# Global attention: weights block-transposed on VectorE, values summed on four 32-row groups, normalised behind the sums

**Profiler page.** One profiled execution on the slowest core, in us unless ns is written; L12 is line 12 of the kernel. 1 busy time (PEld: TensorE's weight loads), 2 busy tenths in 40 slices (PEclk: granted clock), 3 DMA queues, 4 the chain that ended last, 5 costly groups with the idle time before them and its releaser, 6 DMA issues. The chain is left out here.

```text
span 4501.1 us, 98228 instructions
## 1 busy us (share of the span) xinstructions
PE 4176.2 (93%) x35048; PEld 2719.8 (60%) x35048; DVE 4087.6 (91%) x5503; ACT 2794.1 (62%) x4035; POOL 2806.5 (62%) x4595
## 2 busy tenths in 40 slices
PE   5999999999879999999999999999999999999997
PEld 3555555555456666666666666666666666666664
DVE  5888888888779999999999999999999999999995
ACT  4666666666545666666666666666666666666663
POOL 3555555555456666667666766666666666666663
PEclk9999999999989999999999999999999999999998
DMA  1000000000010000100011000100001000001000
GB/s 54 3 6 5 3 3 5 5 3 3 17 36 17 16 16 20 36 19 16 15 31 28 15 17 15 32 27 17 17 19 38 17 16 17 19 18 36 16 16 14
DMA packets 173500, 81.29 MB, mean 18 GB/s; under 512 B 109120, under 2 KB 168512, under 8 KB 172224
## 3 DMA queue, kind: packets, MB, share of 16 engines
q1 hardware_dynamic: 173248, 78.08, 6.4%
HBM read 48.56 MB, written 16.91 MB: 15 GB/s over the span
## 5 line engine op out<-in xcount | busy, mean ns | idle before, releaser
L581 POOL TENSOR_TENSOR pn<-es,rden 128x1024 f32<-128x1024 f32 x192 | 366.3, 1908 | 694.0 <-DVE rden L912 694.0
L675 ACT ACTIVATE y<-ps 128x1024 f32<-128x1024 f32 x384 | 372.2, 1021 | 507.4 <-PE ps L1119 507.4
L565 POOL TENSOR_TENSOR t<-t,ardn 128x1024 f32<-128x1024 f32 x256 | 484.6, 1893 | 301.4 <-DVE ardn L797 301.4
L666 ACT ACTIVATE t<-ps,anm,srn 128x512 f32<-128x512 f32 x512 | 392.5, 770 | 274.8 <-DVE anm L806 274.8
L585 POOL TENSOR_TENSOR t<-t 128x1024 f32<-128x1024 f32 x192 | 454.4, 2367 | 88.3 <-DVE t L864 88.3
L864 DVE TENSOR_TENSOR t<-ps,tabl 128x512 f32<-128x512 f32 x768 | 490.5, 680 | 0.0
L862 DVE TENSOR_TENSOR t<-ps,tabl 128x1024 f32<-128x1024 f32 x384 | 466.8, 1216 | 16.6 <-ACT sq L691 13.4
L587 POOL TENSOR_TENSOR t<-t 128x1024 f32<-128x1024 f32 x192 | 452.7, 2358 | 2.4 <-DVE t L864 2.4
L966 DVE TENSOR_TENSOR qn<-t,rn 128x2048 f32<-128x2048 f32 x192 | 438.1, 2282 | 5.1 <-POOL rn L394 5.1
L922 DVE TENSOR_REDUCE ss<-sq 128x32 f32<-128x2048 f32 x192 | 436.6, 2274 | 0.0
L996 PEld LDWEIGHTS ps<-cst,qn 128*128 128x128 f32 x3072 | 350.0, 141 | 114.2 <-issue 58.4
(11 more groups left out here) (138 smaller groups left out, 8859.4 us busy)
## 6 DMA issues: line engine op xcount, KB each, us to landing
tokens_dram<-x SPq DMA_DIRECT2D x96, 128.0 KB
xs<-tokens_dram SPq DMA_DIRECT2D x192, 64.0 KB, 1.8
xw<-tokens_dram SPq DMA_DIRECT2D x192, 64.0 KB, 1.9
xsh<-x SPq DMA_DIRECT2D x48, 128.0 KB
xsh<-x SPq DMA_DIRECT2D x48, 127.0 KB
wm<-in_l_wqk SPq DMA_DIRECT2D x3, 1024.0 KB, 4.9
wv<-in_l_wv SPq DMA_DIRECT2D x6, 512.0 KB, 3.8
wo<-in_l_wo SPq DMA_DIRECT2D x6, 512.0 KB, 4.6
```

The lines of the kernel that those rows point to most:

```text
L565: nc.gpsimd.tensor_tensor(eA[:, v], eA[:, v], ardn[:, v].unsqueeze(2).to_broadcast([P, 2, SEQ]), ALU.mult).then_inc(a_pn, 1)
L666: e = act.activation(eA[:, j, h], bank(j % 2 * 2 + h), ACT.Exp, bias=anm[:, j, h:h + 1], scale=srn[:, a % 2, j, h:h + 1], accum_out=aden[: ...
```

**Old kernel.**

| | before |
|---|---|
| median of 3 runs, us | 4502.78 (4502.63 to 4504.4) |
| profiled execution, us | 4502.94 (span 4501.1) |
| busy, whole span | PE 93%, DVE 91%, ACT 62%, POOL 62% |
| POOL weights x reciprocals (L565), 128x1024, mean of one | 1893 ns, x256 |
| ACT exponentials (L666), 128x512, mean of one | 770 ns, x512 |
| DVE minimum's forerunner, the maximum (L801), mean of one | 1212 ns, x256 |
| PE scores (L1023) | 290.1 us busy in all |

**Task.**

```python
xn = _layernorm(x, axis=-1)
qkv = xn @ w_qkv                                  # 128 -> 3 x 1024
q, k, v = split_heads(...)                        # 16 heads x 512 tokens x 64
qn = q / maximum(norm(q), EPS); kn = k / maximum(norm(k), EPS)
scale = exp(minimum(logit_scale, MAX_LOG_SCALE))  # one per head
attn = softmax(einsum('bhid,bhjd->bhij', qn, kn) * scale, axis=-1)
out = einsum('bhij,bhjd->bhid', attn, v)
x + out @ w_out + b_out + six_layers(xn)
```

**Change tried.** The factor that scales each query and head is now multiplied into the queries, negated, by GpSimd, with the keys' factor in one operation; so the scores come out negated, their minimum is the bias of the exponential as it stands, and the multiplication of the maximum is gone. The weights are not normalised before they are transposed. VectorE transposes them in blocks of 32x32, SBUF to SBUF, four times a period; so the keys of a block of 128 lie on four groups of 32 partitions, and so do the values, of which the kernel keeps four copies of 32 rows each (written to DRAM and read back four times a period). The sums over keys are 128 matmuls of 32 rows, 64 weight columns and 128 moving columns a period; the four row groups collect in four PSUM banks, each for another 32 queries of every 128. The reciprocals of the sums are spread to 128x512 by GpSimd, transposed by TensorE, copied by ScalarE, and multiplied into the sums as VectorE reads them out of PSUM. Squares of queries and keys move from ScalarE to GpSimd, the copy of the transposed keys from VectorE to ScalarE.

The diff, cut to its core, its indentation reduced (the @@ lines name the engine):

```diff
+vA = qT[:].rearrange("p (v k) d -> p v k d", v=2)
+ones = pT[:].rearrange("p n h q -> p (n h q)")[:, SEQ:2 * SEQ]
+rdenA = pT[:].rearrange("p n h q -> p (n h q)")[:, 0:SEQ]
+rB = pn[:, SEQ:2 * SEQ]
+vrep = (y[:], wm[:, 2 * INNER:4 * INNER].rearrange("p (k d) -> p k d", k=SEQ // WIN))
...
@@ SyncE @@
+    def attend(b, first, last):
+        for a, i, has in periods(b, first, last):
+            v, c = a % 2, b * (PAIRS // 2) + a // 2
+            if has(0):
+                sp.wait_ge(a_vd[v], (c + 1) * 16)
+                past(sp, a_y, i - 1)
+                for g in range(NW):
+                    sp.dma_start(vrep[v][g * WIN:(g + 1) * WIN],
+                                 vd[a % PAIRS].rearrange("(k p) d -> p k d", p=WIN)).then_inc(a_vr[v], 16)
+            if has(2):
+                sp.wait_ge(a_vsb, i + 3)
+                sp.dma_start(vd[(a + 2) % PAIRS].rearrange("(k p) d -> p k d", p=P), vA[:, v]).then_inc(a_vd[v], 16)
...
@@ GpSimd @@
-                    pool.wait_ge(a_rd, t + 1)
-                    nc.gpsimd.tensor_tensor(eA[:, v], eA[:, v], ardn[:, v].unsqueeze(2).to_broadcast([P, 2, SEQ]),
-                                            ALU.mult).then_inc(a_pn, 1)
+            if has(-1):
+                n = i - 1
+                pool.wait_ge(a_rd, n + 1)
+                past(pool, a_rb, n)
+                nc.gpsimd.tensor_tensor(heads(rdenA, NU * 2), heads(ones, NU * 2),
+                                        ardn[:, (a - 1) % 2].rearrange("p u h -> p (u h)").unsqueeze(2)
+                                        .to_broadcast([P, NU * 2, DH]), ALU.mult).then_inc(a_rx, 1)
+            if has(2):
+                n, v = i + 2, a % 2
+                c = (a + 2) % PAIRS
+                pool.wait_ge(a_qk, (n + 1) * 2)
+                past(pool, a_ss, n)
+                groups = qkA[:, v].rearrange("p u c -> p (u c)")
+                nc.gpsimd.tensor_tensor(sqA, groups, groups, ALU.mult).then_inc(a_sq, 1)
+                pool.wait_ge(a_gs, n + 1)
+                newton(pool, a_rs, n, arn[:], ass[:], art[:])
+                root = arn[:].rearrange("p (u c) -> p u c", u=NU)[:, :, 0:2]
+                pool.wait_ge(a_rs, (n + 1) * RS_POOL)
+                nc.gpsimd.tensor_tensor(root, root, sc[:, 2 * c:2 * c + 2].unsqueeze(1).to_broadcast([P, NU, 2]),
+                                        ALU.mult).then_inc(a_sr, 1)
+                pool.wait_ge(a_sr, n + 1)
+                nc.gpsimd.tensor_tensor(heads(groups, NU * 4), heads(groups, NU * 4),
+                                        arn[:].unsqueeze(2).to_broadcast([P, NU * 4, DH]), ALU.mult).then_inc(a_kn, 1)
...
@@ ScalarE @@
+    def exponentials(a, n, j):
+        t = n * NU + j
+        act.wait_ge(a_mx, t + 1)
+        past(act, a_T, t - 3)
+        for h in range(2):
+            e = act.activation(eA[:, j, h], bank(j % 2 * 2 + h), ACT.Exp, bias=amx[:, j, h:h + 1], scale=-1.0,
+                               accum_out=aden[:, a % 2, j, h:h + 1])
+        e.then_inc(a_e, 1)
...
+            if has(-1):
+                exponentials(a - 1, i - 1, 3)
+            if has(2):
+                n = i + 2
+                past(act, a_tk, n - 1)
+                for half, src in enumerate((ps_q, ps_k)):
+                    act.wait_ge(a_p, n * 2 + half + 1)
+                    act.activation(qkA[:, a % 2, 2 * half:2 * half + 2].rearrange("p u c -> p (u c)"), src,
+                                   ACT.Copy).then_inc(a_qk, 1)
+            if has(0):
+                exponentials(a, i, 0)
+            if has(2):
+                n = i + 2
+                act.wait_ge(a_v, n + 1)
+                past(act, a_vd[a % 2], (b * (PAIRS // 2) + a // 2 + 1) * 16)
+                act.activation(vA[:, a % 2].rearrange("p k d -> p (k d)"), ps_v, ACT.Copy).then_inc(a_vsb, 1)
+            if has(-1):
+                n = i - 1
+                act.wait_ge(a_rb, n + 1)
+                past(act, a_ysb, n)
+                act.activation(rB, ps_w, ACT.Copy).then_inc(a_rB, 1)
+            if has(1):
+                act.wait_ge(a_tq, i + 2)
+                act.activation(qTA[:, (a + 1) % 2], ps_q, ACT.Copy).then_inc(a_qT, 1)
+                act.wait_ge(a_tk, i + 2)
+                act.activation(kTA[:, (a + 1) % 2], ps_k, ACT.Copy).then_inc(a_kT, 1)
+            if a == 5 and not last:
+                copy_tokens(b + 1)
+            if has(0):
+                exponentials(a, i, 1)
+                exponentials(a, i, 2)
...
@@ VectorE @@
+    def smallest(n, j):
+        dve.wait_ge(a_s, n * NU + j + 1)
+        nc.vector.tensor_reduce(amx[:, j], bank(j % 2 * 2, 2).rearrange("p (s k) -> p s k", s=2), X,
+                                ALU.min).then_inc(a_mx, 1)
+    def transpose_weights(a, n, j):
+        dve.wait_ge(a_e, n * NU + j + 1)
+        if j == 0:
+            past(dve, a_y, n - 1)
+        nc.vector.transpose(pTA[:, a % 2, :, :, j * WIN:(j + 1) * WIN],
+                            eA[:, j].rearrange("p s (k c) -> p s k c", c=WIN)).then_inc(a_T, 1)
     def attend(b, first, last):
         for a, i, has in periods(b, first, last):
-                    nc.vector.tensor_copy(oTA[:, a % 2], ps_y).then_inc(a_ysb, 1)
-                    dve.wait_ge(a_e, t + 1)
-                    nc.vector.reciprocal(ardn[:, v], aden[:, v]).then_inc(a_rd, 1)
-                    nc.vector.tensor_reduce(amx[:, j], bank(j % 2 * 2, 2).rearrange("p (s k) -> p s k", s=2), X,
-                                            ALU.max).then_inc(a_mx, 1)
-                    dve.wait_ge(a_mx, t + 1)
-                    nc.vector.scalar_tensor_tensor(out=anm[:, j], in0=amx[:, j], scalar=-1.0, in1=srn[:, a % 2, j],
-                                                   op0=ALU.mult, op1=ALU.mult).then_inc(a_nm, 1)
-                    nc.vector.tensor_copy(kTA[:, (a + 1) % 2], ps_a).then_inc(a_kT, 1)
-                    dve.wait_ge(a_pt1, n + 1)
-                    nc.vector.tensor_copy(pTA[:, (a - (j < 2)) % 2, 1, :, v * P:(v + 1) * P],
-                                          ps_pt.rearrange("p (k q) -> p k q", k=NU)).then_inc(a_pT1, 1)
+            if has(-2):
+                n = i - 2
+                dve.wait_ge(a_y, n + 1)
+                past(dve, a_o, n - 1)
+                dve.wait_ge(a_rB, n + 1)
+                nc.vector.tensor_tensor(oTA[:, a % 2].rearrange("p (j g q) -> p j g q", j=NU, g=NW),
+                                        ps_heads[:, :, 0:P].rearrange("p g (j q) -> p j g q", j=NU),
+                                        rB.rearrange("p (j g q) -> p j g q", j=NU, g=NW), ALU.mult).then_inc(a_ysb, 1)
+            if has(0):
+                smallest(i, 0)
+            if has(-1):
+                transpose_weights(a - 1, i - 1, 3)
+                nc.vector.reciprocal(ardn[:, (a - 1) % 2], aden[:, (a - 1) % 2]).then_inc(a_rd, 1)
+            if has(0):
+                smallest(i, 1)
+                transpose_weights(a, i, 0)
+            if has(-2):
+                n = i - 2
+                tokens = acc[:, bass.ds((b - (a < 2)) * SEQ, SEQ)]
+                dve.wait_ge(a_o, n + 1)
+                if (a - 2) % PAIRS == 0:
+                    dve.wait_ge(a_b, b + 1)
+                else:
+                    dve.wait_ge(a_acc, n)
+                nc.vector.tensor_tensor(tokens, tokens, ps_w, ALU.add).then_inc(a_acc, 1)
+            if has(2):
+                n = i + 2
+                dve.wait_ge(a_sq, n + 1)
+                past(dve, a_kn, n)
+                nc.vector.tensor_reduce(ass[:], heads(sqA, NU * 4), X, ALU.add).then_inc(a_ss, 1)
...
+            if has(0):
+                smallest(i, 2)
+                transpose_weights(a, i, 1)
+            if a == 4 and not last:
+                normalize_tokens(b + 1)
+            if has(0):
+                smallest(i, 3)
+                transpose_weights(a, i, 2)
...
@@ TensorE @@
+    def values_times(a, part):
+        for k in range(part * 8, part * 8 + 8):
+            for h in range(2):
+                cols = slice(h * DH, (h + 1) * DH)
+                for g in range(NW):
+                    rows = slice(g * WIN, (g + 1) * WIN)
+                    m = nc.tensor.matmul(ps_heads[cols, g, 0:P], vrep[a % 2][rows, k, cols], pTA[rows, a % 2, h, k],
+                                         start=(k == 0), stop=(k == SEQ // WIN - 1), skip_group_check=True)
+        return m
...
+            if has(0):
+                scores(a, i, 0)
+            if has(2):
+                n, c = i + 2, (a + 2) % PAIRS
+                if c == 0:
+                    pe.wait_ge(a_xtsb, b + (1 if first and a < 0 else 2))
+                past(pe, a_ysb, i - 1)
+                if not has(0):
+                    past(pe, a_qk, n * 2)
+                past(pe, a_kT, n - 1)
+                for u in range(NU):
+                    m = nc.tensor.matmul((ps_q, ps_k)[u // 2][:, u % 2 * 256:(u % 2 + 1) * 256], xnT[:, u * P:(u + 1) * P],
+                                         wqkA[:, c], start=True, stop=True)
```

(187 more changed lines are left out.)

95 lines of the change are left out of this document (removed).

**After the run.** The kernel now needs 1.7% less time.

| | before | after |
|---|---|---|
| median, us | 4503.59 (4502.63 to 4506.17) | 4426.02 (4424.64 to 4428.51) |
| ratio | | 0.9827, 95% interval 0.981 to 0.9845 |
| span of the profiled execution, us | 4501.1 | 4426.6 |
| global attention ends (GpSimd's clearing of `kpad`), us | 1235.6 | 1161.7 |
| instructions in all | 98,228 | 124,361 |

The kernel became 77.6 us faster, 1.7%. The attention ends 73.9 us earlier, so practically all of the gain lies there, and the six layers kept their times.

A forecast was written before the change was run, and what follows sets the result against it. Global attention was taken to be bound by TensorE, busy 17.3 of 18.2 us a period. A period of 16.6 us saves 1.6 us 64 times, 100 us, giving 4400 us, 4340 to 4520 in 8 of 10 cases.

The forecast's parts named there:

- the main mechanism: TensorE in global attention: transposes and wide value matmuls, 9.3 us a period, counted as 8, give way to small value matmuls.
- the sum: Global attention: period likeliest 16.6 us, between 16 (eight tiles) and 18 (four); 1.6 us saved 64 times, 100 us.
- both paces: Value matmuls on TensorE: 7.8 us a period at four tiles, nearer 4 at eight; TensorE 17.6 or 14 us.
- new wait: VectorE after the reciprocal: idle through GpSimd's spreading, a transpose, the second scores and semaphores, 2.7 us in all.
- The strongest way to the other side: TensorE's small matmuls sharing a row group wait, above 35 ns each; period 19 us, kernel 4555 us; slower 0.22.

**Why the prediction came near, and which step missed.**

The prediction was 4400 us, 4340 to 4520, with 0.68 for faster; measured were 4426.02 us, a gain of 77.6 instead of 103 us. The way and the main mechanism came out as forecast; the sum lacked a term.

**The main cause of the gain.** TensorE bound the attention, busy 381.1 of 400 us; the change takes 32 transposes and the wide value matmuls off it and puts small matmuls in their place, which run on eight tiles of 32 rows and 64 columns at once: 128 instructions in 2.09 us. The period falls from 18.2 to 15.2 us where nothing disturbs it. With the same matmuls ordered so that only four tiles can work at a time, 128 instructions took 3.36 us, the plain period about 17.4 us, and the kernel 4510.93 us (one run): the gain was gone. The prediction held both paces open (16 us a period with eight tiles, 18 with four); the chip works on eight, and TensorE's work in a short period is 13.8 us, 14 as forecast for that case. The Trainium skill ("TensorEngine Tiling (Array Packing)", Available Configurations and Key Properties) lists eight tiles for 32x64 and says that different tiles load weights and multiply in parallel, with which the trace agrees at 16 ns an instruction.

**VectorE and its new wait.** The forecast gave VectorE 13.2 us of work a period and 2.7 us of waiting for the second scores, which stand behind the spread and transposed reciprocals. Measured were 12.2 us (neighbouring instructions overlap in the records, the minimum and the transpose follow each other 1.14 us apart) and 2.94 us, together the 15.2 us of the short period. With the second scores moved ahead of that transpose the wait was 1.41 us and the kernel took 4345.44 us, about 80 us less: this chain set the short period, not TensorE's work. Leaving out half of the value matmuls shortened the short period only to 14.9 us.

**The step that missed.** The sum gave one length, 16.6 us, "in between" eight and four tiles, to all 64 periods, and had no term for fetching instructions. No period is long because of a pace between the two: the undisturbed ones take 15.2 us. With eight tiles all at 15.2 us the gain would have been some 3.0 us times 64, 190 us. From the first to the last reciprocal the 63 periods took 1073.9 us, 17.0 us each and 116 us more than 63 times 15.2. By the estimates below two thirds or more of this is the term that the sum lacked, the loading of TensorE's instructions.

- The batch loop grew from 1548 to 4940 matmul instructions and weight loads. Before, the loop fetched none of them once it was running; now it fetches 22 packets of 16 KB a batch. At each of the five jumps back from one batch to the next TensorE stands still twice, and the period takes 24.6 instead of 15.2 us, 47 us in all. With TensorE's loop over the batches written out, and nothing else changed, the kernel took 4384.46 us and the attention ended 43.9 us earlier.
- Within the value matmuls the instructions run out too, for up to 2.1 us, most often in every second period. All 18 such pauses above 0.4 us between 340 and 900 us end 1.2 to 1.5 us after an instruction packet has landed. With half of the value matmuls these waits fell from 26.0 to 5.8 us in a stretch of 560 us, with the slower order of four tiles to 6.6 us. The Trainium skill ("Runtime: NRT & Kernel Launch", Instruction fetch mechanics) calls the cost of crossing a block of 16 KiB mostly hidden. At 16 ns a matmul instruction it is not: the 26.0 us of pauses decide.
- After some pauses the granted clock is at the 1.2 GHz level (0.66 and 0.50 in the 4 us from 710 us), which made one group of values 3.18 us long. In the 560 us it stood there for 58 us, 41 of them at the four jumps back; with the loop written out it was 14 us. The remainder of the 116 us, near 55, is put down to the pauses in the values and the clock after them. No run took the two apart; outside the jumps the low level held for 17 us of the 560, which cost at most half of that (an estimate), beside 26.0 us of pauses.
- Seven times a period holds the next batch's normalisation, 2.1 us on VectorE. Before, that period was only 1.1 us longer than its neighbours (19.3 against 18.2). With half of the value matmuls, where this period has no pause in the values, it was 2.1 to 3.0 us longer (17.0 to 17.9 against 14.9). So in the kernel after it is taken to count in full, some 15 us in all, an estimate.

**The traffic of the four copies** was not priced, and rightly weighs little: with the copies read only once the kernel took 4407.04 us, ratio 0.9789 against 0.9827, some 17 us; the turn of the loop was 2 to 3 us shorter, the pauses in the values nearly the same (22.1 against 26.0 us in 560).

**The strongest way to the other side**, small matmuls that block each other above 35 ns each, did not happen; they run at 16 ns. That the forecast lay within 26 us of the measured time is in part luck. Two errors offset each other: the undisturbed period was put at 16.6 us and took 15.2, and the loading, which was not seen, brought the mean to 17.0.

**What to carry to other kernels.**

Small matmuls pay when their order lets all row and column tiles work at once; the order alone was worth 85 us here (4426.02 against 4510.93 us). But count the instructions beside the nanoseconds: a loop body that TensorE could keep (1548 matmuls and loads) ran without fetching, one of 2906 or 4940 cost 7 to 9 us at every turn, and dense runs of value matmuls stopped until the next packet had landed. When the busiest engine is relieved, follow the chain of the next one from wait to wait: to exchange one pair of neighbours in TensorE's order, the second scores and the transposed reciprocals, was worth as much (4426.02 to 4345.44 us) as the whole change.

**What was not expected of the hardware.**

- A jump back lengthens its period by 9.4 us with the copies' traffic, about 7 us without it, and 7.4 us with traffic and a body of 59% of the size. TensorE's two pauses there are as long with the smaller body (7.1 to 8.0 us) as with the full one (7.0 to 7.6): the size of a body that isn't kept hardly matters to them.
- A pause in the values ends 1.2 to 1.6 us after a packet of instructions has landed, in all six kernels with the new values.
- Instruction packets arrive about 4 us apart in the dense part (at 673.1, 677.2 and 681.5 us), while 128 value matmul instructions with their loads are gone in 2.1 us.
- After the pause of 1.8 us that ended at 709.6 us the granted clock was 0.66 and then 0.50. Not every such pause was followed by this: of the eight longest in the values between 340 and 900 us (1.58 to 2.12 us) five were, and two of 1.83 and 1.85 us were not.
